# Two-layer graph kernel: new load queue for the features, four rounds per strip, and another order of the norms and of the last strips

## The edit

- `x` is loaded by SyncE's queue: group 0 first, group 1 ahead of the chunks, the others between the first chunks; the biases, `gamma` and the last weight go behind chunk 8 of that queue. ScalarE's queue keeps the first two weights.
- The sweep of the next strip is cut in four portions of five pairs in place of seven, each followed by two groups of products.
- The norms' steps between the layers stand in another order among the first sweeps, and the four products with `turned` that end the first layer come after the third sweep round; the two loads that reuse `turned` come later in the queue.
- `z` is added in the second layer by a product of `ident` with `E` into the bank of `o_turn`, and `finish` has one VectorE operation less.
- The last four loads are single-strip chunks: both of strip 8, then both of strip 9; strip 8 is turned and finished between them.

```diff
-T_GROUPS = 7
+T_ROUNDS = 4
...
+LATE = 6
+TAIL = (NJ // RES - 1, RES * NQ - 4)
...
+        def tail_part(m):
+            i = m - TAIL[1]
+            return NQ - 2 + i % 2, NJ - RES + i // 2
...   (SyncE)
+            load_x(0)
             sp.dma_start(diag[0:USERS, :], ...)
...
+            load_x(1)
             for c in range(NJ * NQ):
...
                 load(slot[c % NS][:, :, :], slot_loaded[c % NS], c % NQ, (c // NQ + RES) % NJ)
+                if c + 2 < NG:
+                    load_x(c + 2)
+                if c == NS - 1:
+                    sp.wait_ge(weights_zeroed, 3)
+                    for v, d in ((beta_b, beta), (bias_b, b1)):
+                        sp.dma_start(v[:, :], ...).then_inc(consts_loaded, 16)
+                    for h in half:
+                        sp.dma_start(gamma_col[h, :], ...).then_inc(consts_loaded, 16)
+                        sp.dma_start(W_out[h, h], W1).then_inc(weights_loaded[2], 16)
-            for m in range(SPARE):
+            for m in range(SPARE - 2):
...
-                elif m == 9:
-                    sp.wait_ge(h_done, 3)
...
+                    if k == 1 and m == LATE:
+                        sp.wait_ge(h_done, 3)
+                        load_spare(SPARE - 2)
+                        load_spare(SPARE - 1)
...
+                    if (k, m) >= TAIL:
+                        load(view, landed, *tail_part(m))
+                    else:
+                        sp.dma_start(pair[m], ...).then_inc(landed, 16)
...   (ScalarE)
-            load_x(0)
             act.wait_ge(weights_zeroed, 3)
             load_w(0, WM[:, 0, :], W_u)
-            load_x(1)
             load_w(1, WM[:, 2, :], W_i)
-            for g in range(2, NG):
-                load_x(g)
-            for v, d in ((beta_b, beta), (bias_b, b1)):
-                act.dma_start(v[:, :], ...).then_inc(consts_loaded, 16)
-            for h in half:
-                act.dma_start(gamma_col[h, :], ...).then_inc(consts_loaded, 16)
-            load_w(2, W_out, W1)
             act.wait_ge(eps_ready, 1)
...
-            for k in range(NJ // RES):
+            for k in range(NJ // RES - 1):
...
+            for J in range(NJ - RES, NJ):
+                copy_oT(J)
+                finish(J)
...   (VectorE, finish)
-                v.tensor_tensor(o, o_turn[i], E[:, blocks, :], ALU.add).then_inc(o_read, 1)
+                v.tensor_tensor(o, o_turn[i], rows(dinv[:, blocks], JB), ALU.mult).then_inc(o_read, 1)
                 dve.wait_ge(o_read, J + 1)
-                after(1, v.tensor_tensor(o, o, rows(dinv[:, blocks], JB), ALU.mult))
...   (TensorE, h_step)
-                for n in range(UNITS * JB):
-                    u, jb = n // JB, n % JB
-                    if not final and n < T_GROUPS:
-                        t_pairs(step + 1, n * HS // T_GROUPS, (n + 1) * HS // T_GROUPS)
+                for n in range(T_ROUNDS):
+                    u, jb = n * UNITS // T_ROUNDS, n * UNITS * JB // T_ROUNDS % JB
+                    if not final:
+                        t_pairs(step + 1, n * HS // T_ROUNDS, (n + 1) * HS // T_ROUNDS)
...
-                    last = h_group(step, u, jb)
-                    if jb == JB - 1:
+                    for i in range(UNITS * JB // T_ROUNDS):
+                        last = h_group(step, u, jb + i)
+                    if jb + i == JB - 1:
...   (TensorE, second layer)
+            def tail_sweep(m):
+                view, landed, loads = resident(m % RES, m // RES)
+                q, J = tail_part(m)
+                pe.wait_ge(landed, (loads + NJ // RES - 1) * 16)
+                for b in range(q * CB, (q + 1) * CB):
+                    last = sweep(bank[J % 4], view, b)
+                last.then_inc(chunk_swept, 1)
             def turn_o(J):
-                pe.wait_ge(oT_ready, J + 1)
                 if J >= RES:
                     pe.wait_ge(o_read, J - RES + 1)
+                mm(bank[4 + J % RES][:, 0:JB * F], ident[:, :], E[:, J * JB:(J + 1) * JB, :], start=True, stop=True)
+                pe.wait_ge(oT_ready, J + 1)
                 for jb in range(JB):
-                    last = mm(o_turn[J % RES][:, jb, :], ..., start=True, stop=True)
+                    last = mm(o_turn[J % RES][:, jb, :], ..., start=False, stop=True, skip_group_check=True)
...   (TensorE, order between the layers)
+            sum_h(0)
             turn_h(0)
-            sum_h(0)
             turn_h(1)
             sum_h(1)
-            pe.wait_ge(moved_act, NJ * len(ACT_MOVES))
-            pe.wait_ge(moved_pool, NJ * len(POOL_MOVES))
-            last_products((0, 1))
             turn_y(0)
-            last_products((2, 3)).then_inc(h_done, 1)
             sum_y(0)
             project_y(0)
             turn_y(1)
             first_round(0)
-            turn_h(2)
-            sum_h(2)
             sum_y(1)
             project_y(1)
             first_round(1)
+            turn_h(2)
+            sum_h(2)
+            first_round(2)
+            pe.wait_ge(moved_act, NJ * len(ACT_MOVES))
+            pe.wait_ge(moved_pool, NJ * len(POOL_MOVES))
+            last_products(range(JB)).then_inc(h_done, 1)
...
+                    if (k, m) == (TAIL[0], TAIL[1] + 1):
+                        turn_o(NJ - RES)
-            for s in range(RES):
-                turn_o(NJ - RES + s)
+            turn_o(NJ - 1)
```

More of the change, by code:

```diff
@@ L246, in load, with load_x @@
                 sp.dma_start(view, adj_rows[:, q * CB:(q + 1) * CB, J * JW:(J + 1) * JW]).then_inc(landed, 16)
+            def load_x(g):
+                sp.dma_start(X[:, g * GB:(g + 1) * GB, :], x_rows[:, g * GB:(g + 1) * GB, :])\
+                  .then_inc(x_loaded[g], 16)
+            load_x(0)
             sp.dma_start(diag[0:USERS, :], diag_u.rearrange("(b p) -> b p", p=P)).then_inc(scales_loaded, 16)
@@ L260, in _, with load_spare @@
                 load(slot[c % NS][:, :, :], slot_loaded[c % NS], c % NQ, (c // NQ + RES) % NJ)
-            for m in range(SPARE):
+                if c + 2 < NG:
[3 more added lines that the diff above has]
+                    for v, d in ((beta_b, beta), (bias_b, b1)):
+                        sp.dma_start(v[:, :], d.unsqueeze(0).to_broadcast([P, F])).then_inc(consts_loaded, 16)
+                    for h in half:
+                        sp.dma_start(gamma_col[h, :], gamma.rearrange("(f o) -> f o", o=1)).then_inc(consts_loaded, 16)
+                        sp.dma_start(W_out[h, h], W1).then_inc(weights_loaded[2], 16)
+            def load_spare(m):
+                load(spare[m], spare_loaded[m], max(m - 1, 0), 1 if m == 0 else 0)
+            for m in range(SPARE - 2):
                 if m == 0:
@@ L267, in _ @@
                     sp.wait_ge(h_done, 1 if m == 2 else 2)
-                elif m == 9:
-                    sp.wait_ge(h_done, 3)
-                load(spare[m], spare_loaded[m], max(m - 1, 0), 1 if m == 0 else 0)
+                load_spare(m)
             for k in range(1, NJ // RES):
@@ L280, in _ @@
                         sp.wait_ge(chunk_swept, RES * (NQ - 1) + (k - 2) * RES * NQ + m + 1)
-                    sp.dma_start(pair[m], adj_rows[:, m * WB:(m + 1) * WB, k * RES * JW:(k + 1) * RES * JW])\
-                      .then_inc(resident(s, q)[1], 16)
+                    view, landed, _ = resident(s, q)
+                    if (k, m) >= TAIL:
+                        load(view, landed, *tail_part(m))
+                    else:
+                        sp.dma_start(pair[m], adj_rows[:, m * WB:(m + 1) * WB, k * RES * JW:(k + 1) * RES * JW])\
+                          .then_inc(landed, 16)
         @block.gpsimd
@@ L353, in _ @@
         def _(act):
-            def load_x(g):
-                act.dma_start(X[:, g * GB:(g + 1) * GB, :], x_rows[:, g * GB:(g + 1) * GB, :])\
-                   .then_inc(x_loaded[g], 16)
             def load_w(i, to, w):
@@ L360, in load_w @@
                     act.dma_start(to[r, r], w).then_inc(weights_loaded[i], 16)
-            load_x(0)
             act.wait_ge(weights_zeroed, 3)
             load_w(0, WM[:, 0, :], W_u)
-            load_x(1)
             load_w(1, WM[:, 2, :], W_i)
-            for g in range(2, NG):
-                load_x(g)
-            for v, d in ((beta_b, beta), (bias_b, b1)):
-                act.dma_start(v[:, :], d.unsqueeze(0).to_broadcast([P, F])).then_inc(consts_loaded, 16)
-            for h in half:
-                act.dma_start(gamma_col[h, :], gamma.rearrange("(f o) -> f o", o=1)).then_inc(consts_loaded, 16)
-            load_w(2, W_out, W1)
             act.wait_ge(eps_ready, 1)
@@ L421, in square_h @@
             def square_h(g):
+                act.wait_ge(h_done, 2 if g < NG - 1 else 3)
                 if g == NG - 1:
@@ L450, in root_y @@
                                      scale=1.0 / F).then_inc(std_y_ready, 1)
+            square_h(0)
             copy_hT(0)
-            square_h(0)
             copy_hT(1)
+            root_h(0)
             square_h(1)
-            root_h(0)
```

(66 more changed lines are left out.)

## The program it belongs to

```
# layer 0
u = par_u[0] * par_u[1] * (diag_u[:, None] * ego_u @ W_u) + ego_u
i = par_i[0] * par_i[1] * (diag_i[:, None] * ego_i @ W_i) + ego_i
e = concatenate([u, i])
h = adj @ (adj.T @ e)
h = (h - mean(h)) * rsqrt(var(h) + 1e-5) * ln_gamma + ln_beta + x
x = layernorm(x + h)
# layer 1
deg  = adj.sum(axis=0) + 1
dinv = where(deg > 0, rsqrt(deg), 0)
z    = dinv[:, None] * (x @ W)
x    = layernorm(x + relu(dinv[:, None] * (adj.T @ z + z) + b))
```

## Baseline

| what | value |
|---|---|
| time, median of 3 runs | 670.77 us (670.51 to 672.86) |
| the profiled execution: own time, span | 669.55 us, 667.8 us |
| PE busy | 607.5 us, 91% of the span |
| DVE, ACT, POOL busy | 48%, 21%, 16% |
| PE busy from 90 to 400 us | 310.0 of 310.0 us |
| DMA share and rate, 90 to 400 us | 0.75, 267 GB/s |
| DMA share and rate, 475 to 655 us | 1.00, 397 GB/s |
| median time from issue to landing, 1 MB chunk into a slot | 8.1 us |
| first load of the second pass over `adj` issued (SyncE) | 410.35 us |
| sweep of its last chunk begins, released by DMA | 652.02 us |
| `finish` of the second last strip begins on VectorE | 655.79 us |
| its store is issued | 660.56 us |
| the last store is issued | 665.39 us |

### Profiler output for the unedited kernel

How to read it: one execution, slowest core, us unless ns; L and a number is a source line. 1 busy time by engine, 2 the same in 40 slices (tenths; PEclk the granted TensorE clock), 3 DMA queues, 4 the chain that set the end, 5 groups by cost and what they waited for, 6 DMA issues and landing times.

```text
span 667.8 us, 15832 instructions
## 1 busy us (share of the span) xinstructions
PE 607.5 (91%) x7290; PEld 279.2 (42%) x7290; DVE 319.3 (48%) x357; ACT 138.5 (21%) x208; POOL 106.8 (16%) x126
## 2 busy tenths in 40 slices
PE   2498999999999999999999999999999999778772
PEld 1343444544545454544545457554343333112111
DVE  1177585877858585866848486231040404004004
ACT  0201524060604214060603215411000101001001
POOL 2080404040402204040402204010000000000000
PEclk9999999999999999999999999999999999999997
DMA  8948769869595979969595923999999999999990
GB/s 246 356 154 302 252 233 341 292 236 330 201 341 199 340 251 313 320 213 335 209 327 200 360 67 130 386 399 408 409 409 413 408 413 409 413 410 409 414 362 16
DMA packets 92197, 204.10 MB, mean 306 GB/s; under 512 B 14780, under 2 KB 14820, under 8 KB 92132
## 3 DMA queue, kind: packets, MB, share of 16 engines
q1 hardware_dynamic: 80724, 200.31, 80.2%
q10 hardware_dynamic: 11408, 2.79, 1.9%
HBM read 201.78 MB, written 1.31 MB: 304 GB/s over the span
## 4 chain that ended last, share of the span: by engine, by line
PE 77%; DMA 14%; ACTq 3%; DVE 3%; ACT 1%; issue 1%; DVEq 0%
PE psum L723 32%; PE psum L815 22%; DMA slot<-in_adj_dram 11%; PE psum L905 11%; PE psum L823 5%; DMA turned<-in_adj_dram 3%; PE psum L717 2%; PE psum L764 2%; ACTq L370 2%; DVE cut L571 1%; ACTq L355 1%; PE psum L777 1%; PE psum L887 1%; PE psum L915 1%; PE psum L876 1%; PE psum L791 1%
## 5 line engine op out<-in xcount | busy, mean ns | idle before, releaser
L571 DVE STREAM_TRANSPOSE cut<-slot 128x2048 f32<-128x2048 f32 x80 | 177.8, 2281 | 79.4 <-PE psum L815 79.1
L723 PE MATMUL psum<-slot,E 128*64 128x512 f32 x872 | 202.8, 599 | 0.0
L815 PE MATMUL psum<-cut,T 32*64 32x256 f32 x5120 | 155.2, 379 | 2.4 <-ACT T L389 1.3
L815 PEld LDWEIGHTS psum<-cut,T 32*64 32x64 f32 x5120 | 111.0, 131 | 69.5 <-issue 46.0
L341 POOL COPY turned<-cut_last 32x1024 f32<-32x1024 f32 x80 | 82.9, 1036 | 279.4 <-PE psum L823 252.3
L723 PEld LDWEIGHTS psum<-slot,E 128*64 128x64 f32 x872 | 57.4, 136 | 113.3 <-issue 113.3
L398 ACT ACTIVATE turned<-cut_last 32x1024 f32<-32x1024 f32 x80 | 84.4, 1055 | 15.3 <-DVE cut_last L571 8.3
L905 PE MATMUL psum<-slot,E 128*64 128x512 f32 x288 | 68.7, 598 | 9.9 <-DMA slot<-in_adj_dram 9.9
L389 ACT ACTIVATE T<-T 32x256 f32<-32x256 f32 x60 | 24.8, 414 | 249.8 <-DVE T L549 248.6
L665 DVE TENSOR_TENSOR T<-psum,E 128x256 f32<-128x256 f32 x10 | 4.2, 425 | 147.0 <-PE psum L915 146.5
L905 PE MATMUL psum<-cut,E 128*64 128x512 f32 x224 | 53.5, 598 | 7.0 <-DMA cut<-in_adj_dram 7.0
(11 more groups left out here) (110 smaller groups left out, 270.1 us busy)
## 6 DMA issues: line engine op xcount, KB each, us to landing
slot<-in_adj_dram SPq DMA_DIRECT2D x136, 1024.0 KB, 8.1
cut<-in_adj_dram SPq DMA_DIRECT2D x35, 1024.0 KB, 18.3
cut_last<-in_adj_dram SPq DMA_DIRECT2D x10, 1024.0 KB, 15.9
turned<-in_adj_dram SPq DMA_DIRECT2D x10, 1024.0 KB, 18.3
X<-in_x_dram ACTq DMA_DIRECT2D x5, 256.0 KB, 13.3
out_dram<-T ACTq DMA_DIRECT2D x10, 128.0 KB, 9.7
T<-in_L_gnn_W_u_dram ACTq DMA_DIRECT2D x2, 16.0 KB, 2.8
T<-in_L_gnn_W_i_dram ACTq DMA_DIRECT2D x2, 16.0 KB, 7.4
```

The lines of the kernel that those rows point to most:

```text
L571: v.transpose(to.rearrange("p c (j k r) -> p j k c r", j=JB, r=Q32), slot[c % NS][:, :, :].rearrange("p k (j c r) -> p j k c r", j=JB, r=Q ...
L723: return mm(acc[half[b % 2], :], E[:, b, :], view[:, b % CB, :], start=(b < 2), stop=(b >= NB - 2))
L815: last = mm(acc[half[h], a, u * 2 * P:(u + 1) * 2 * P], T[step % 2][rows_a, jb, (c - a) % 4, :], cut[u][rows_a, c, h, :, jb * P:(jb + 1) * P],
```

## Expected

Three limits: ScalarE's load queue at the start, TensorE in the strips, DMA in the second pass from 410 us. Savings 14 + 6.4 + 0 + 3.7 = 24 us gave 647 us, between 641 and 654 us.

## Timing with the edit

Faster: a run takes 4.1% less time than it did.

The changed kernel takes 644.49 us (median of 4 runs, 642.17 to 647.68) against 671.82 us (4 runs, 670.51 to 673.80) of the kernel before: a ratio of 0.9594, 95% interval 0.9544 to 0.9644, or 27.3 us less in the medians. The two profiled executions have spans of 642.3 and 667.8 us, 25.5 us apart. Four marks in both traces split them: the turn of the first strip's `t` (first product of `turn_t`), the turn of the last strip's, the issue of the first load of the second pass over `adj`, and the end.

The account below looks back on a forecast made before the run.

Parts of the forecast that it names:

- The start: At kernel start TensorE waits 14.9 us for ScalarE issuing loads; first projection at 11 to 13 us, saving 13 to 15 us.
- The step's reckoning for the chunks: At the start, nine chunks and x need about 28 us, TensorE asks for the ninth near 37 us: little loss.
- The portions: In the strips, a change between sweep and products costs 0.24 us; three rounds fewer in nine strips give 6.4 us.
- The portions and the loads: In the strips, larger portions outrun the loads; half a landing, 4 us, waited in each of nine strips gives 683 us.
- The second pass: Second pass over adj, DMA-limited from 410 us; new norm order starts sweeps 3 us earlier, moves end at most 1 us.
- The tail: At the end, 11.7 us after the last load instead of 15.8 us, less 0.4 us for smaller rows: 3.7 us.

## Review

### Why the prediction was right in its total, and which step was mis-sized

Two things carry the result. Moving `x` and the small loads off ScalarE's queue is the larger: with those loads alone put back there, the kernel took 657.6 us, 13.1 us more than the changed kernel's 644.5 us. Cutting the next strip's sweep into four portions is the other: with seven portions alone put back, it took 656.2 us, 11.7 us more (in its profile the strips alone took 11.1 us more). Together that is 24.8 us of the 27.3 us between the medians. The prediction was 647 us, from 14 us at the start, 6.4 us in the strips, nothing in the second pass and 3.7 us at the end; the two profiled executions give 12.65 us, 9.06 us, and 3.76 us for the second pass and the end together. That the total came within 3 us of the measured 644.5 us is in part luck: in these profiles a start 1.4 us under its forecast offsets half of the 2.7 us by which the strips gained more.

**The start.** The step said that TensorE stands waiting for ScalarE, which stands in its own queue issuing loads, and that 13 to 15 us would go. The cause is shown by putting the loads back: the wait of 14.8 us for ScalarE returned. The size was nearly met, taken at the turn of the first strip (where its sum is complete and is turned for the products): 12.65 us in the profiled execution, where the first chunk landed at 12.6 us, and 14.3 to 14.5 us in the profiles of the five altered kernels that kept the loads on SyncE's queue (the first chunk at 10.8 to 10.9 us in the four of them that load `x` in the same order). The path to it was different. The first projection, `x` by the weights, started at 8.7 us and not at 11 to 13 us, because the weights, with no `x` ahead of them on their queue, were there at 6.8 us instead of 11.4 us (11.5 us with the loads put back). The next projections then came 3.9 us apart instead of 2.2 us, each waiting for a group of `x` queued behind a 1 MB chunk. And that pace cost little either: with all of `x` ahead of the chunks the projections ran 2.2 us apart, but the sweeps then waited for chunks and the first strip was ready at 43.7 us, as in the other runs. The step's reckoning for the chunks, about 28 us for nine chunks and `x` while TensorE asks for the ninth near 37 us, was too short: in the changed kernel the ninth landed at 37.7 us and its sweep began at 39.7 us. Little was lost, as forecast, but by 2 us and not by 9: the chunks are the next limit, right behind.

**The portions: the mis-sized term.** The step said that fewer switches between the sweep and the products save time, and so they did. It priced a switch at 0.24 us by comparing a single group (1.91 us) with the mean of a run of two (1.82 us). But a run of two holds one switch itself: its first group takes 1.91 us and its second 3.64 - 1.91 = 1.73 us. The switch costs 0.18 us in the products and 0.15 us in the sweep, 0.33 us together, and three rounds 1.0 us a strip. Seven portions put back gave 37.80 us a strip against 36.80 us. Nine strips at 1.0 us would be 9.1 us instead of 6.4 us, but that the measured 9.06 us is the same number is chance. The first strip gained 2.4 us: the step had left out that TensorE waited 1.33 us there for the copies of `T`, which the longer first portion covers. Seven strips gained 1.0 us each, and one, at 38.25 us, lost 0.4 us. With `x` and the small loads back on ScalarE's queue and the four portions kept, the strips took 10.5 us less than in the kernel before.

**The portions and the loads.** The way to a slower kernel that the prediction named, portions that run ahead of the loads, did not occur in the changed kernel, with five pairs in a portion: no wait for a chunk stands in its strips. Two other kernels with four portions had two such waits each, 1.0 and 1.4 us in all. With ten pairs in a portion it does occur: that kernel took 703.9 us, with 23.0 us of waits for chunks in its strips and another 22.2 us of idle time inside its long runs of products. So the margin is small with four portions and gone with two.

**The second pass.** The step said that DMA limits it from 410 us on, and that the new order of the norms moves the end by no more than 1 us. This held, as far as the runs can tell. With the new order, and the last four loads put back to half chunks of both last strips, the last sweep began 241.36 us after the first load, against 241.67 us before. With the old order put back the median was 645.2 us, 0.7 us from the changed kernel's, within the spread of the runs. Its profile, though, had 2.6 us more from the first load to the end, at a granted clock of 0.54 between the layers. Kernels with the new order at 0.50 had as much more, and the kernel before, with the old order at 1.00, did not have it. So the longer pass goes with the low clock under either order; no run sets the clock by itself.

**The tail.** The step put the time from the last load to the end at 11.7 us instead of 15.8 us, and took off 0.4 us for the smaller rows of the last loads: 3.7 us. From the start of the last sweep to the end it took 11.69 us instead of 15.78 us, and that sweep began 0.33 us later after the first load than before: 3.76 us, with both parts met. As the prediction said, the last strip still waits for ScalarE, which copies its sum only after the other strip's store is issued: its finish starts 6.6 us after the other's. Of the 3.76 us the single-strip tail is worth 2.5 us in the profiles (with half chunks put back alone the stretch from the first load to the end took 256.2 us in place of 253.7 us; the medians, 645.2 and 644.5 us, do not tell the two apart). The shorter finish, one VectorE operation less in each of two, gives 0.9 us (15.78 to 14.86 us from the last sweep to the end, with half chunks in both). The remaining 0.3 us lie in the pass itself.

### What to carry to other kernels

An engine that both issues loads and computes first thing can hold up the whole start by its queue alone: look at what stands between its first transfer and its first operation, and at which queue the small transfers block. When a cost per switch is read from a trace, compare the last member of a run with the first, not a single with the mean of a run that holds a switch itself. Before a portion is made longer, list when each load in it is wanted and when its buffer comes free: here five pairs fitted, with little to spare, and ten did not.

### What the hardware showed that was not expected

**The clock between the layers.** After the last tiled products of the first layer TensorE has about 2 us of little work, in the kernel before (0.47 us busy of 2.1 us) as in the changed kernel (0.31 us of 2.0 us). In the kernel before the granted clock stayed at 1.00 through it. In the changed kernel it fell to 0.50 at the lowest in the next 12 us (mean 0.67 over 10 us), and with seven portions it lay at 0.50 for about 14 us, that is at 1.2 in place of 2.4 GHz, although the order of the work between the layers is that of the changed kernel. The Trainium skill, "TensorE: Matmul & The Clock Gate", section "What's actually happening", says that the number of slow matmuls at a kernel's start varies from run to run of the same kernel. The traces agree as far as they go, from kernels that differ elsewhere: the first projection, the same eight records, took 2.68 to 3.75 us at the start of the six kernels that load `x` on SyncE's queue. Here, in the middle, the clock differs too, 0.67 against 0.50 for the same order of work. It matters here because the sweeps free the buffers of the second pass: in the five kernels that have both the new order of the norms and the new tail, the stretch from the first load of the second pass to the end took 253.69, 253.70 and 254.26 us where the clock's mean over those 10 us was 0.67, 0.69 and 0.83, and 256.85 and 257.16 us where it was 0.50. That the slow sweeps hold back the loads is argued from these five and from the lower rates of the transfers, not tested by itself.

**VectorE beside GpSimd.** In the first strip of the kernels with the early start, VectorE's copies of `T`, 285 ns each in the median, took up to 1330 ns while GpSimd doubled `x` and added `beta`; the six took 3.81 us in the changed kernel. With the loads on ScalarE's queue again GpSimd was done by then, and they took 1.86 us. The Trainium skill, "SBUF — State Buffer", section "Who interferes with whom", says that VectorE's copies can take a pair of ports that it shares with GpSimd, and that one then blocks the other for a whole instruction; the trace agrees with 1330 ns against 285 ns beside GpSimd operations of 1.3 to 1.6 us. An earlier start had moved two pieces of work onto each other that were apart before.

**Idle time in long runs of products.** With all four groups in one run, the run was broken by idle times of up to 2.2 us that the profile calls "issue", 22.2 us in 16 pieces. With runs of two groups one strip of the changed kernel took 38.25 us instead of 36.8 us, with 0.39 us of such time in its sweep. The trace shows what they follow: the DMA queue that the page of the profile calls "instruction" moved 57 packets of 16 KB, and each of the 16 pieces ended 1.2 to 1.6 us after one of these packets had ended, as did the one in the changed kernel's long strip (1.4 us) and, in every profile, the idle time of 0.8 to 1.5 us just behind the last tiled products of the first layer. So TensorE seems to stand there without instructions; that is read from these times, and no run tests it.
